# Up and gate of a feed-forward block by seven block products in place of eight

**Trace summary.** How to read it: one execution, slowest core, us unless ns; L and a number is a source line. 1 busy time by engine, 2 the same in 40 slices (tenths; PEclk the granted TensorE clock), 3 DMA queues, 4 the chain that set the end, 5 groups by cost and what they waited for, 6 DMA issues and landing times.

```text
span 1911.3 us, 24781 instructions; the slowest of 8 cores (1907.5 to 1911.3 us)
## 1 busy us (share of the span) xinstructions
PE 1844.5 (97%) x9112; PEld 811.9 (42%) x9112; DVE 359.6 (19%) x580; ACT 483.4 (25%) x733; POOL 224.1 (12%) x334
## 2 busy tenths in 40 slices
PE   6999999999989999999999999999989999999994
PEld 2433333444434444444444444444434444444442
DVE  0233333153501011011101101110152000000015
ACT  0277776644111111111111111111241000000001
POOL 3000100075600000000000000000000000000100
PEclk9999999999999999999999999999999999999997
DMA  9536723547898788787787886877922534544525
GB/s 145 83 54 101 111 45 98 113 81 125 124 152 105 86 97 94 89 94 94 92 93 91 97 91 88 99 94 85 115 25 50 96 70 83 99 71 81 98 42 176
DMA packets 84899, 178.07 MB, mean 93 GB/s; under 512 B 12432, under 2 KB 45328, under 8 KB 84784
## 3 DMA queue, kind: packets, MB, share of 16 engines
q0 software_dynamic: 40848, 132.42, 52.2%
q1 hardware_dynamic: 43936, 44.07, 13.4%
HBM read 273.08 MB, written 12.59 MB: 149 GB/s over the span
## 4 chain that ended last, share of the span: by engine, by line
PE 88%; DMA 5%; DVE 2%; issue 2%; ACT 1%; POOL 1%; DVEq 0%; ACTq 0%; SPq 0%; POOLq 0%
PE ps L644 22%; PE ps L565 22%; PE ps L549 22%; PE ps L401 10%; PE ps L414 2%; PE ps L430 2%; DMA xbuf<-x 2%; DVE zmix L914 2%; DMA wslot<-wu 2%; PE ps L433 1%; PE ps L535 1%; PE ps L581 1%; DMA wslot<-wg 1%; PE ps L449 1%; PE ps L457 1%
## 5 line engine op out<-in xcount | busy, mean ns | idle before, releaser
L549 PE MATMUL ps<-xm,wslot 128*128 128x512 bf16 x2048 | 463.7, 379 | 4.0 <-DMA wslot<-wu 4.0
L565 PE MATMUL ps<-xm,wslot 128*128 128x512 bf16 x2048 | 463.6, 379 | 2.2 <-DMA wslot<-wg 2.2
L644 PE MATMUL ps<-zmix,wslot 128*128 128x512 bf16 x2048 | 457.0, 379 | 0.9 <-DVE zmix L914 0.9
L549 PEld LDWEIGHTS ps<-xm,wslot 128*128 128x128 bf16 x2048 | 200.0, 98 | 246.9 <-issue 6.7
L565 PEld LDWEIGHTS ps<-xm,wslot 128*128 128x128 bf16 x2048 | 200.1, 98 | 244.3 <-issue 3.5
L644 PEld LDWEIGHTS ps<-zmix,wslot 128*128 128x128 bf16 x2048 | 200.1, 98 | 243.1 <-issue 2.1
L909 DVE SCALAR_TENSOR_TENSOR hact<-ps,fmisc,silu 128x512 bf16<-128x512 f32 x128 | 96.0, 750 | 793.6 <-ACT silu L758 793.6
L758 ACT ACTIVATE silu<-ps,fmisc 128x512 f32<-128x512 f32 x128 | 87.9, 687 | 367.5 <-PE ps L565 367.5
L746 ACT CAST zt<-ps 128x512 bf16<-128x512 f32 x128 | 74.9, 585 | 385.9 <-PE ps L535 380.9
L696 ACT ACTIVATE e<-ps 128x1024 bf16<-128x1024 f32 x192 | 148.4, 808 | 62.4 <-PE ps L414 62.4
L401 PE MATMUL ps<-xbuf,wq 128*128 128x512 bf16 x512 | 126.4, 381 | 0.0
(11 more groups left out here) (104 smaller groups left out, 907.3 us busy)
## 6 DMA issues: line engine op xcount, KB each, us to landing
wslot<-wu POOLq DMA_DIRECT2D x68, 512.0 KB, 11.4
wslot<-wg POOLq DMA_DIRECT2D x68, 512.0 KB, 8.9
wslot<-wd POOLq DMA_DIRECT2D x64, 512.0 KB, 5.8
zmix<-zt SPq DMA_DIRECT2D x256, 64.0 KB, 9.3
wq<-wq POOLq DMA_DIRECT2D x16, 512.0 KB, 7.4
wo<-wo POOLq DMA_DIRECT2D x16, 512.0 KB, 11.3
r<-x SPq DMA_DIRECT2D x8, 1024.0 KB, 12.4
wkv<-wkv POOLq DMA_DIRECT2D x8, 512.0 KB, 21.5
```

The source lines that it names most:

```text
L549: mm = t.matmul(pU[i % 2], w93[at_u % SLOTS][:, k, :], xm3[half][:, k, :], start=(k == 0), stop=(k == 15))
L565: mm = t.matmul(pG[i % 2], w93[at_g % SLOTS][:, k, :], xm3[half][:, k, :], start=(k == 0), stop=(k == 15))
L644: mm = t.matmul(pU[d % 2], w93[at_d % SLOTS][:, v % 16, :], z3[half][:, v, :], start=(v == 0), stop=(v == 63))
```

**Timings so far.**

| engine | busy us | share of the span |
|---|---|---|
| TensorE, matmuls (PE) | 1844.5 | 97% |
| TensorE, weight loads (PEld) | 811.9 | 42% |
| ScalarE (ACT) | 483.4 | 25% |
| VectorE (DVE) | 359.6 | 19% |
| GpSimd (POOL) | 224.1 | 12% |
| DMA, GpSimd's queue (weights, cast) | 132.42 MB | 52.2% of 16 engines |
| DMA, the other queue | 44.07 MB | 13.4% of 16 engines |

**Computes.**

```python
x = layernorm(x + attention(x))                  # 32 heads, 8 KV heads, causal, window 1024
z = fwht(x * SU_ug) / 64                         # normalised Walsh-Hadamard transform over 2048
up   = z @ W_up.T   * (Wscale_ug[:8192] * 64)    # 8192 x 2048
gate = z @ W_gate.T * (Wscale_ug[8192:] * 64)    # 8192 x 2048
h = fwht(silu(gate) * up * SU_dp) / 64           # transform over 8192
y = h @ W_down.T * (Wscale_dp * 64)              # 2048 x 8192
out = layernorm(x + y)
```

**Patch.** Jobs 0 to 11 (tiles 0 to 5) and the last eight (tiles 60 to 63) stay as they are. Tiles 6 to 59 are taken in 27 units of two tiles. In a unit, for up (a = 0) and for gate (a = 1), the two tiles, the two halves of the 2048 inputs and the two token halves form a 2x2 by 2x2 block product, computed in the Strassen-Winograd form with seven products of 8 matmuls. VectorE makes four sums of the token blocks once (`token_sums`) and four sums of weight blocks for each unit (`weight_sums`), one unit ahead; ScalarE copies partial results out of PSUM (`sc_seed`, `sc_p5`, `sc_u2`), and VectorE adds them back. Weight slots become three groups of four tiles. The sums and the third group lie where `zmix` lay, so mixed tiles of jobs 0 to 119 go to DRAM and come back in four pieces per token half while the last jobs run.

```diff
-SLOTS = 9
+UNITS = 27
+HEAD, TAIL = 12, 120
+GROUP_SLOT = [8, 0, 4]
+RING9 = [0, 1, 2, 3, 12, 4, 5, 6, 7]
...
 def up_sequence():
 
     seq = [(m, 0) for m in range(6)] + [(4, 1), (5, 1)] + [(m, 1) for m in range(4)]
-    seq += [(6, 0), (7, 0)]
-    for m in range(8, 64):
-        seq += [(m, 0), (m - 2, 1)]
-    return seq + [(62, 1), (63, 1)]
+    for n in range(UNITS):
+        m = 6 + 2 * n
+        seq += [(m + 1, 1), (m, 1), (m + 1, 0), (m, 0)]
+    return seq + [(m, half) for half in range(2) for m in range(60, 64)]
 
...
+    dz = nc.dram_tensor("zscratch", [2, 64, 128, 512], BF16, kind="Internal").ap()
...
+    zl = [dz[half].rearrange("m (b w) n -> (m b) w n", b=2) for half in range(2)]
...
+    wgrp = [at(f"wgroup{k}", (128 + 16 * k) * KB if k < 2 else 48 * KB, 4 * 2048, BF16) for k in range(3)]
+    wslot12 = at("wslot12", 196 * KB, 2048, BF16)
+    wsum = [at(f"wsum{k}", (64 + 16 * k) * KB, 4 * 2 * 1024, BF16) for k in range(2)]
+    tsum = at("tsum", 96 * KB, 4 * 8 * 512, BF16)
+    p5_t = [at(f"p5_{k}", (32 + 2 * k) * KB, 512, F32) for k in range(2)]
+    u2_t = [at(f"u2_{k}", (36 + 2 * k) * KB, 512, F32) for k in range(2)]
...
+    bX, bY, bZ = [bank[0], bank[6]], [bank[1], bank[7]], [bank[4], bank[5]]
...
+    later, tile_of, slot_of, unit_at = [], {}, [], []
+    for m in range(6):
+        tile_of[(m, 0)] = tile_of[(m, 1)] = len(later)
+        used = plain_count(UP_AT[(m, 1)])
+        later += [(dwu[m], pe_up, used), (dwg[m], pe_ga, used)]
+        slot_of += [2 * m, 2 * m + 1]
+    for n in range(UNITS):
+        m, e = 6 + 2 * n, 14 * n
+        unit_at.append(len(later))
+        later += [(dwu[m], pe_prod, e + 13), (dwu[m + 1], pe_prod, e + 11),
+                  (dwg[m], pe_prod, e + 14), (dwg[m + 1], pe_prod, e + 12)]
+        slot_of += [GROUP_SLOT[n % 3] + k for k in range(4)]
+    AT_TAIL = len(later)
+    for m in range(60, 64):
+        tile_of[(m, 0)] = tile_of[(m, 1)] = len(later)
+        used = plain_count(UP_AT[(m, 1)])
         later += [(dwu[m], pe_up, used), (dwg[m], pe_ga, used)]
...
+    slot_of += [RING9[(n - AT_TAIL) % 9] for n in range(AT_TAIL, len(later))]
...
+        def product(out, weights, moving, first):
+            for k in range(8):
+                mm = t.matmul(out, weights[:, k, :], moving[:, k, :], start=(first and k == 0), stop=(k == 7),
+                              skip_group_check=True)
+            mm.then_inc(pe_prod, 1)
+
+        def unit(n):
+            i0, at_n, sums = HEAD + 4 * n, unit_at[n], ws5[n % 2]
+            raw = [w93[slot_of[at_n + 2 * a + b]] for a in range(2) for b in range(2)]
+            b11, b21, b22 = xm3[0][:, 0:8, :], xm3[0][:, 8:16, :], xm3[1][:, 8:16, :]
+            for a in range(2):
+                t.wait_ge(*landed9(at_n + 2 * a))
+                if a == 0:
+                    t.wait_ge(ve_h, i0 - 1)
+                product(bX[a], raw[2 * a][:, 0:8, :], b11, True)
+            mix_h(i0 - 1)
+            t.wait_ge(ve_s1, n + 1)
+            t.wait_ge(ve_t1, 1)
+            for a in range(2):
+                if n >= 1:
+                    t.wait_ge(ve_c12, 2 * n - 1 + a)
+                product(bZ[a], sums[:, 0, a], ts4[:, 0], True)
+            t.wait_ge(ve_s2, n + 1)
+            t.wait_ge(ve_t2, 1)
+            for a in range(2):
+                t.wait_ge(sc_seed, 2 * n + 1 + a)
+                product(bX[a], sums[:, 1, a], ts4[:, 1], False)
+            t.wait_ge(ve_s34, 2 * n + 2)
+            t.wait_ge(ve_t34, 2)
+            for a in range(2):
+                t.wait_ge(sc_u2, 2 * n + 1 + a)
+                product(bX[a], sums[:, 2, a], ts4[:, 2], False)
+            for a in range(2):
+                t.wait_ge(sc_p5, 2 * n + 1 + a)
+                product(bZ[a], sums[:, 3, a], b22, False)
+            mix_h(i0)
+            for a in range(2):
+                t.wait_ge(ve_c22, 2 * n + 1 + a)
+                product(bX[a], raw[2 * a + 1][:, 8:16, :], ts4[:, 3], False)
+            mix_h(i0 + 1)
+            for a in range(2):
+                product(bY[a], raw[2 * a][:, 8:16, :], b21, False)
+            mix_h(i0 + 2)
+
+        for i in range(HEAD):
+            plain(i)
+        for n in range(UNITS):
+            unit(n)
+        for i in range(TAIL, 128):
...
+            if j % 8 == 0:
+                t.wait_ge(zl_in[half][j // 8], 16)
...
+            if 2 <= i < TAIL + 2:
+                s.wait_ge(zd_out[i % 2], 16 * (i // 2))
+            elif i >= TAIL + 2:
+                s.wait_ge(zs_out[i % 2], 32 * ((i - TAIL) // 2))
...
+        for n in range(UNITS):
+            i0, e = HEAD + 4 * n, 14 * n
+            s.wait_ge(ve_h, i0)
+            for a in range(2):
+                s.wait_ge(pe_prod, e + 1 + a)
+                s.copy(out=bY[a], in_=bX[a]).then_inc(sc_seed, 1)
+            take_z(i0 - 1)
+            for a in range(2):
+                s.wait_ge(pe_prod, e + 3 + a)
+                s.copy(out=p5_t[a][:, :], in_=bZ[a]).then_inc(sc_p5, 1)
+            for a in range(2):
+                s.wait_ge(pe_prod, e + 5 + a)
+                s.copy(out=u2_t[a][:, :], in_=bX[a]).then_inc(sc_u2, 1)
+            s.wait_ge(ve_c22, 2 * n + 2)
+            silu(i0, p5_t[1][:, :])
+            take_z(i0)
+            s.wait_ge(ve_c12, 2 * n + 2)
+            silu(i0 + 1, u2_t[1][:, :])
+            s.wait_ge(pe_prod, e + 12)
+            silu(i0 + 2, bX[1])
+            take_z(i0 + 1)
+            s.wait_ge(pe_prod, e + 14)
+            silu(i0 + 3, bY[1])
+            take_z(i0 + 2)
...
+            if i in (TAIL + 1, TAIL + 3):
+                half = (i - TAIL) // 3
+                s.wait_ge(ve_h, TAIL)
+                s.wait_ge(zd_out[0], 16 * (TAIL // 2))
+                s.wait_ge(zd_out[1], 16 * (TAIL // 2))
+                for c in range(4):
+                    s.dma_start(out=z3[half][0:120, 16 * c:16 * c + 16, :],
+                                in_=zl[half][0:120, 16 * c:16 * c + 16, :]).then_inc(zl_in[half][c], 16)
...
+        def token_sums():
+            b11, b21 = xm[0][:, 0:4096], xm[0][:, 4096:8192]
+            b12, b22 = xm[1][:, 0:4096], xm[1][:, 4096:8192]
+            t1, t2, t3, t4 = [tsum[:, 4096 * k:4096 * k + 4096] for k in range(4)]
+            v.wait_ge(ve_xm, 32)
+            v.wait_ge(gp_x2, 32)
+            v.tensor_tensor(out=t1, in0=b12, in1=b11, op=ALU.subtract).then_inc(ve_t1, 1)
+            v.tensor_tensor(out=t3, in0=b22, in1=b12, op=ALU.subtract).then_inc(ve_t34, 1)
+            v.wait_ge(ve_t1, 1)
+            v.tensor_tensor(out=t2, in0=b22, in1=t1, op=ALU.subtract).then_inc(ve_t2, 1)
+            v.wait_ge(ve_t2, 1)
+            v.tensor_tensor(out=t4, in0=b21, in1=t2, op=ALU.subtract).then_inc(ve_t34, 1)
+
+        def weight_sums(n):
+            g, o = wg5[n % 3 - 1 if n % 3 else 2], ws4[n % 2]
+            a11, a12, a21, a22 = g[:, :, 0, 0, :], g[:, :, 0, 1, :], g[:, :, 1, 0, :], g[:, :, 1, 1, :]
+            for k in range(4):
+                v.wait_ge(*landed9(unit_at[n] + k))
+            if n >= 2:
+                v.wait_ge(pe_prod, 14 * (n - 1))
+            else:
+                v.wait_ge(x2_out[1], 256)
+            v.tensor_tensor(out=o[:, 0], in0=a21, in1=a22, op=ALU.add).then_inc(ve_s1, 1)
+            v.tensor_tensor(out=o[:, 2], in0=a11, in1=a21, op=ALU.subtract).then_inc(ve_s34, 1)
+            v.wait_ge(ve_s1, n + 1)
+            v.tensor_tensor(out=o[:, 1], in0=o[:, 0], in1=a11, op=ALU.subtract).then_inc(ve_s2, 1)
+            v.wait_ge(ve_s2, n + 1)
+            v.tensor_tensor(out=o[:, 3], in0=a12, in1=o[:, 1], op=ALU.subtract).then_inc(ve_s34, 1)
...
+            if i == 8:
+                token_sums()
+        weight_sums(0)
+        for n in range(UNITS):
+            i0, e = HEAD + 4 * n, 14 * n
+            if n + 1 < UNITS:
+                weight_sums(n + 1)
+            for a in range(2):
+                v.wait_ge(sc_p5, 2 * n + 1 + a)
+                v.wait_ge(pe_prod, e + 7 + a)
+                v.tensor_tensor(out=p5_t[a][:, :], in0=bX[a], in1=p5_t[a][:, :], op=ALU.add).then_inc(ve_c22, 1)
+            v.wait_ge(ve_c22, 2 * n + 1)
+            activate(i0, p5_t[0][:, :])
+            for a in range(2):
+                v.wait_ge(sc_u2, 2 * n + 1 + a)
+                v.wait_ge(pe_prod, e + 9 + a)
+                v.tensor_tensor(out=u2_t[a][:, :], in0=bZ[a], in1=u2_t[a][:, :], op=ALU.add).then_inc(ve_c12, 1)
+            v.wait_ge(ve_c12, 2 * n + 1)
+            activate(i0 + 1, u2_t[0][:, :])
+            activate(i0 + 2, bX[0])
+            activate(i0 + 3, bY[0])
...
+            elif n < 12:
+                g.wait_ge(z1_out[1], 256)
             else:
-                g.wait_ge(later[n - SLOTS][1], later[n - SLOTS][2])
-            g.dma_start(out=ring9[n % SLOTS][:, :], in_=later[n][0]).then_inc(ring_in[n % SLOTS], 16)
+                of = before_in_slot[n]
+                if of is not None:
+                    g.wait_ge(later[of][1], later[of][2])
+                else:
```

(118 more changed lines are left out.)

**After the run.** New time over old: 0.9707, so faster.

1855.5 us against 1911.2 us: the ratio is 0.9707 (95% interval 0.9694 to 0.9721), a gain of 56 us where 93 us of matmuls were taken away.

The account below looks back on a forecast made before the run. TensorE, busy all 600 us of up and gate, was taken as the bound: 1911.8 - 93 (matmuls) + 5 (late weights) + 17 (waiting at the end) = 1841 us, 8 in 10 between 1820 and 1868.

Parts of the forecast that it names:

- 432 matmuls at 0.216 us are 93 us: Tiles 6 to 59: removing 16 matmuls in each of 27 units saves 93 us; a unit takes 25.05 us against 28.5.
- Sums and copies stay off the path: In the units, VectorE's added sums, additions and products and ScalarE's six copies each stay below 16 us of 25.
- 2 us at the first units and 3 us over the others for late weights: Weights must come faster in 25.05 us units, DMA share 0.80 becoming about 0.91; it fits barely, with these waits allowed.
- 17 us of new waiting at the end: Last jobs to last mix: reloading 15.7 MB takes 112 us at 141 GB/s against about 97 us; 17 us allowed.

**Why the prediction was nearly right, and which term was off.**

The time lay in the range, 14.5 us above the forecast of 1841 us. One term was 25 us too small, and the others together some 11 us too cautious (5 us of late weights that did not come, 4.8 us won in the first twelve jobs, 1.6 us more than planned in the units). That the miss is not larger is luck: the two errors have nothing to do with each other.

- *432 matmuls at 0.216 us are 93 us.* This held and is the main cause of the measured outcome. The work of one unit (two tiles for both token halves) fell from 28.5 to 25.03 us, and the 27 units together took 94.6 us less than the same jobs before; with the removed products computed again the kernel took 1947.8 us, 92.3 us more than the 1855.5 us after the change.
- *Sums and copies stay off the path.* Held: TensorE is busy 676.0 of 676.0 us in the units. The four weight sums take 1.22 us each, at the low end of the estimate of 1.2 to 2.2 us. The Trainium skill, "VectorE: DVE Perf Modes", in the section on the perf-mode tier table, gives 1224 ns for a bf16 tensor_tensor of 2048 columns at its 2x mode; the trace's 1216 to 1225 ns agree.
- *2 us at the first units and 3 us over the others for late weights, at a DMA share of 0.91.* Too cautious: the share in the units was 0.59 though the weights came faster, no unit waited for a weight tile, and the first twelve jobs became 4.8 us shorter.
- *17 us of new waiting at the end.* The step that missed: 42 us were lost, and not by the way foreseen. The prediction let the last mix wait for the reload, the 15.7 MB of mixed tiles that come back from DRAM, at 141 GB/s: 112 us against about 97 us that it had for them. Neither figure is what the traces show. The DMA engines moved 207 GB/s from 1230 to 1340 us. The 97 us stand in no row; in the kernel before, 119 us pass from the start of the second of the last eight jobs (1331.1) to the end of the last mix (1450.4). And no wait names a reloaded piece. But while the DMA engines were full, the 64 KB scatters of the last eight tiles were late: they took 19.3 us at the median and 25 to 27 us on the chain, where 9.3 us were usual before. They go out of two buffers, ScalarE stood 69.7 us in front of these, and TensorE waited 24 us more than before in the last jobs (26.0 against 1.6) and 8 us more at the first mixes (9.7 against 1.8). Idle gaps also cost clock: behind one of 5.94 us the granted clock of the next 6.2 us was 0.55, most of it at the lower level (1.2 GHz), and 16 matmuls took 6.24 us, from their start to that of the next group, instead of 3.45. With the groups behind the gaps of 5.15 us (4.85 us) and 2.91 us (4.81 us) that makes 5.6 us; 24 + 8 + 5.6 is 38 of the 42 us.

That the reload is the cause is shown: with a sixteenth of its bytes the kernel took 1813.6 us, 41.9 us less, with scatters of 9.9 us. That the two buffers are not the root is shown too: with eight the kernel took 1840.0 us, since a scatter of 43 us then held up the first mix for 19.9 us. Nor is the order of the two halves: with the second one issued three jobs later, the slowest core of an undisturbed die came to 1847.4 instead of 1852.0 us.

Open: how much of a scatter's delay is plain volume, and how much the size of the reload's packets (15.73 MB in 1080 packets, 14.6 KB each). With the same bytes in 15,600 packets of 1 KB, issuing held ScalarE for 28.8 and 42.2 us, and the kernel needed 1878.7 us; its scatters landed in 12.5 us. From 1250 to 1330 us the reload moved nearly as much there, 13.03 MB against 13.88, with the DMA engines at least 80% busy throughout in both, and the scatters took 13.0 us instead of 19.3. So the bytes of the reload alone do not set the delay. That the packets do is not shown: the slow issuing also left fewer scatters (8 for 12) and less of the weights (0.52 for 2.90 MB) in that stretch. The Trainium skill, "DMA: Bandwidth & Descriptors", section "Queues, rings and completion order", says that an engine takes turns between the queues with work and drains a whole packet before it switches. The landing times of 19.3 us beside large packets and 12.5 us beside small ones agree with that, if what the profile counts as a packet is the same unit, which no run here shows.

**What to carry to other kernels.**

Fewer products paid in full here, 94.6 us for 93 us of matmuls, in a stage where TensorE had no gap and the other engines had the time; read both from the stage, not from the page's averages. If the change sends data away and back, price its return not only by when the last byte is needed but by what else uses the DMA engines in that stretch: list each small transfer behind which an engine waits, and see how many buffers lie between. A deeper ring in front of full engines gave back 15.5 of 42 us here. Whether a reload that is spread over an earlier stretch gives back more was not tried: the DMA share of 0.59 in the units leaves time for it, but in this kernel its destination still holds the sums then.

**What the runs showed of the hardware that was not expected.**

Mixed tiles written to DRAM as 128 rows took much less of the DMA engines' time than those scattered into two partitions. From 700 to 1200 us, queues (packets, MB, share of the engines) and the tile's issues (KB each, median us to landing), before:

```profile
q0 software_dynamic: 10114, 36.82, 65.6%
q1 hardware_dynamic: 11269, 9.23, 14.7%
...
zmix<-zt SPq DMA_DIRECT2D x140, 64.0 KB, 8.9
```

and after:

```profile
q0 software_dynamic: 10944, 39.85, 51.8%
q1 hardware_dynamic: 11520, 10.49, 6.9%
...
zscratch<-zt SPq DMA_DIRECT2D x80, 128.0 KB, 2.2
```

The share of the tiles' queue fell by half for more bytes, the landing from 8.9 to 2.2 us for twice the size, and the weights too took less engine time per MB (65.6 / 36.82 = 1.8% before, 51.8 / 39.85 = 1.3% after). Which of the two changes, the writes or the weights coming four at a time, did that was not tried.

An issue on ScalarE's queue took 0.3 to 1.5 us for pieces of 120 rows of 16 KB, but 5.1 us at the median (0.3 to 12.2 us) for pieces of 960 runs of 1 KB, and ScalarE did nothing else in that time.
